# Attention scores computed transposed, the norm skewed over its tiles, and q, k and v made in halves

**Profiler page.** One profiled execution on the slowest core, in us unless ns is written; L12 is line 12 of the kernel. 1 busy time (PEld: TensorE's weight loads), 2 busy tenths in 40 slices (PEclk: granted clock), 3 DMA queues, 4 the chain that ended last, 5 costly groups with the idle time before them and its releaser, 6 DMA issues.

```text
span 4112.8 us, 50450 instructions; the slowest of 8 cores (3972.0 to 4112.8 us)
## 1 busy us (share of the span) xinstructions
PE 3143.7 (76%) x18498; PEld 1741.2 (42%) x18498; DVE 960.0 (23%) x2062; ACT 643.6 (16%) x1236; POOL 961.5 (23%) x1025
## 2 busy tenths in 40 slices
PE   1599777499645656665656799899999998996887
PEld 1344222134223333333333556565656656564333
DVE  6500111000034444444444010101111111110334
ACT  2111000001023333333332101010101101010000
POOL 1000000400100000000000555455555555552000
PEclk9999888699866767666767899999999999998998
DMA  6444322710431101010100799293995849216787
GB/s 172 108 66 70 50 41 41 104 30 36 88 75 31 33 29 35 28 38 25 39 24 17 139 192 190 66 186 82 170 205 93 165 102 200 63 42 158 214 244 233
DMA packets 313466, 403.60 MB, mean 98 GB/s; under 512 B 221792, under 2 KB 222336, under 8 KB 302992
## 3 DMA queue, kind: packets, MB, share of 16 engines
q0 software_dynamic: 195376, 234.63, 31.8%
q1 hardware_dynamic: 110944, 140.57, 11.3%
q10 hardware_dynamic: 6912, 25.17, 1.9%
HBM read 964.38 MB, written 106.99 MB: 260 GB/s over the span
## 4 chain that ended last, share of the span: by engine, by line
PE 65%; DVE 10%; issue 9%; another core or an unknown queue 7%; ACT 4%; DMA 3%; DVEq 1%; ACTq 0%; SPq 0%
PE psA L1025 13%; PE psB L1042 10%; PE psB L871 6%; PE psA L871 5%; PE psA L1042 5%; PE psB L955 5%; PE psB L943 4%; PE psA L993 4%; ACT p_sb L546 3%; DMA ct_sb<-ctxT_d 3%; PE psA L902 3%; PE psB L902 3%; DVE pT_sb L730 2%; PE psB L1070 2%
## 5 line engine op out<-in xcount | busy, mean ns | idle before, releaser
L405 POOL DMA_INDIRECT w_sb<-w_t,widx_sb x736 | 727.8, 989 | 928.9 <-PE psB L907 288.0
L1025 PE MATMUL psA<-xgT_sb,w_sb 128*128 128x256 bf16 x5888 | 692.8, 279 | 78.2 <-issue 73.8
L1025 PEld LDWEIGHTS psA<-xgT_sb,w_sb 128*128 128x128 bf16 x5888 | 586.0, 100 | 186.0 <-issue 102.8
L943 PE MATMUL psB<-cmat_sb,p_sb 128*128 128x128 bf16 x2176 | 265.1, 279 | 288.0 <-DVE p_sb L774 148.0
L546 ACT ACTIVATE p_sb<-psA,bnd_sb 128x1024 bf16<-128x1024 f32 (+7 forms) x384 | 329.1, 861 | 794.6 <-PE psA L993 401.8
L1042 PE MATMUL psB<-w_sb,hT_sb 128*128 128x512 bf16 x1952 | 438.1, 382 | 0.0
L558 ACT ACTIVATE hT_sb<-psA,b_sb 128x256 bf16<-128x256 f32 x368 | 166.2, 472 | 1312.9 <-PE psA L1025 901.8
L943 PEld LDWEIGHTS psB<-cmat_sb,p_sb 128*128 128x128 bf16 x2176 | 182.7, 121 | 370.4 <-issue 348.5
L442 POOL DMA_DIRECT2D ctxT_d<-cte_sb x64 | 35.4, 552 | 1105.3 <-DVE cte_sb L739 1060.8
L1042 PEld LDWEIGHTS psB<-w_sb,hT_sb 128*128 128x128 bf16 x1952 | 192.2, 99 | 230.8 <-issue 7.4
L993 PE MATMUL psA<-kt_sb,qh_sb 128*128 128x512 bf16 (+3 forms) x640 | 216.7, 450 | 55.9 <-ACT p_sb L546 43.2
(11 more groups left out here) (156 smaller groups left out, 2169.4 us busy)
## 6 DMA issues: line engine op xcount, KB each, us to landing
y_d<-y_sb SPq DMA_DIRECT2D x92, 512.0 KB
xt_sb<-x SPq DMA_DIRECT2D x16, 1024.0 KB, 6.2
wqk_sb<-w_qkv POOLq DMA_DIRECT2D x32, 512.0 KB, 8.8
x_sb<-x SPq DMA_DIRECT2D x16, 1024.0 KB, 16.1
out<-o_sb SPq DMA_DIRECT2D x16, 1024.0 KB, 5.5
w_sb<-w_t,widx_sb POOLq DMA_INDIRECT x736
xn_d<-xnt_sb SPq DMA_DIRECT2D x16, 512.0 KB, 7.1
qT_d<-ev_sb ACTq DMA_DIRECT2D x16, 512.0 KB, 6.4
```

The costliest lines, as they stand in the source:

```text
L405: gp.indirect_dma_start(out=dst, out_offset=None, in_=table, in_offset=bass.IndirectOffsetOnAxis(idx, 0), bounds_check=last, oob_is_err=Fa ...
L943: i = t.transpose(ps_tr3[:, at:at + 128], p_sb[:, sl:sl + 128], ident_sb)
L1025: i = t.matmul(ps_f1[n % 3], w1_sb[:, ib * E + kt * 128:ib * E + (kt + 1) * 128], xgT_view[b % 2][:, kt, :], start=(kt == 0), stop=(kt == ...
```

**Starting point.**

| what | before |
|---|---|
| time, median of 3 runs | 4121.12 us (4061.4 to 4155.7) |
| the profiled execution: its time, and the span of its slowest core | 4114.39 us, 4112.8 us |
| spans of the 8 cores | 3972.0 to 4112.8 us |
| mean granted TensorE clock, slowest core | 0.860 |
| busy share of the span: PE, DVE, ACT, POOL | 76%, 23%, 16%, 23% |
| the chain that ended last, by engine | PE 65%, DVE 10%, issue 9%, another core or an unknown queue 7%, ACT 4%, DMA 3% |

**Computes.**

```python
xn = _layernorm(x)
qkv = xn @ W_qkv + b_qkv                      # 2048 -> 3 * 2048
att = softmax(where(causal, q @ k.T / sqrt(128), -inf))
attn = (att @ v) @ W_out + b_out
probs = softmax(xn @ gate_w); top 2 of 8, renormalised, times alpha
ffn = sum over the two experts of gelu(xn @ fc1_w + fc1_b) @ fc2_w + fc2_b
out = x + attn + ffn
```

**Patch.**

- Norm: ACT makes both sums (of x and of its squares), there are three x buffers in place of two, and the transposes have four PSUM slots; a tile's variance is made one tile ahead and its transposes are copied one tile behind. The gate's matmuls run per tile.
- q, k and v: each block is made in two halves of 1024 columns, in three PSUM buffers. The q and k biases are added in ACT's copy, the v bias in a copy that DVE makes. The sums of squares of k have a PSUM buffer of their own and are issued behind the next half's matmuls. The stores move from ACT's queue to SP's.
- POOL's queue: the v weights are loaded between the q and k weights; the first heads are awaited before the first expert's fc1 weights, and the first fc2 weights are gathered before attention.
- Attention: scores are computed with keys on the partitions and 512 queries in the free dimension, in units of two key tiles. The bound enters as a matmul of one row, the exponential writes what the product with v reads, and the row sums come from a matmul with ones; the product is divided by them when it is copied out. There are no transposes and no scaling of the scores.

The core of the diff (removed lines are in the listing above):

```diff
...
+        ps_h = [psA[:, 0:1024], psA[:, 1024:2048], psB[:, 0:1024]]
+        ps_kn = psB[:, 1024:2048]
...
+        ps_s = [psA[:, 0:1024], psA[:, 1024:2048]]
+        ps_ctx = [psB[:, 0:512], psB[:, 512:1024]]
+        ps_sum = [psB[:, 1024:1536], psB[:, 1536:2048]]
...
+        units = []
+        unit_of = {}
+        for gi in range(NG):
+            g = gi % 4
+            unit_of[gi] = len(units)
+            for kt in range(0, 4 * g + 4, 2):
+                qa, qb = max(0, kt - 4 * g), max(0, kt + 1 - 4 * g)
+                units.append((gi, [(kt, qa, 0), (kt + 1, qb, (4 - qa) * 128)],
+                              (8 - qa - qb) * 128))
+        unit_of[NG] = len(units)
+        n_units = len(units)
+        ring = [("N", 0), ("N", 1)]
+        for n in range(n_units):
+            gi = units[n][0]
+            if n == unit_of[gi] and gi % 4 == 2 and gi // 4 + 1 < H:
+                ring += [("N", 2 * (gi // 4 + 1)), ("N", 2 * (gi // 4 + 1) + 1)]
+            ring.append(("S", n))
+        slot_of = {x: r % 2 for r, x in enumerate(ring)}
...
+                for jb in range(2 * H):
+                    load_wqk(jb)
+                    if 8 <= jb < 8 + NI:
+                        it = jb - 8
+                        gp.dma_start(out=wv_sb[:, it * E:(it + 1) * E],
+                                     in_=wqkv_v[:, it, 2 * E:3 * E]).then_inc(s_wv, 16)
...
+                for sl in range(2):
+                    gp.wait_ge(s_k[sl], 32)
+                    gp.wait_ge(s_q[sl], 16)
                 for c in range(16):
                     gather_w1(0, c)
...
+                for c in range(16):
+                    gather_w2(0, c)
...
+                    sc.activation(sq_sb, xt, AF.Copy,
+                                  accum_out=st12[:, c0:c0 + 1]).then_inc(sq_done, 1)
+                    sc.wait_ge(sq_done, 2 * tt + 1)
+                    sc.activation(sq_sb, xt, AF.Square,
+                                  accum_out=st12[:, c0 + 1:c0 + 2]).then_inc(sq_done, 1)
...
+                    sc.activation(ev_sb[:, (n % 4) * 1024:(n % 4 + 1) * 1024], ps_h[n % 3],
+                                  AF.Identity, bias=bqkT_sb[:, jb:jb + 1]).then_inc(qkev_done, 1)
...
+                    if n >= NPT:
+                        sc.wait_ge(pv_done, n - NPT + 1)
+                    pt = (n % NPT) * 1024
+                    sc.activation(pT_sb[:, pt:pt + width], ps_s[slot_of[("S", n)]][:, 0:width],
+                                  AF.Exp, scale=SCALE).then_inc(e_done, 1)
...
+                def variance(tt):
+                    st = stat(tt)
+                    v.wait_ge(sq_done, 2 * tt + 2)
+                    chain(v.tensor_scalar(st[2], st[0], 1.0 / E, None, ALU.mult))
+                    chain(v.tensor_mul(st[3], st[2], st[2]))
+                    chain(v.scalar_tensor_tensor(st[4], st[1], 1.0 / E, st[3],
+                                                 ALU.mult, ALU.subtract))
+                    v.tensor_scalar(st[4], st[4], EPS, None, ALU.add).then_inc(var_done, 1)
+                variance(0)
                 for tt in range(NT):
                     sl = tt % 2
+                    xt = xt_sb[:, (tt % 3) * E:(tt % 3 + 1) * E]
                     xnt = xnt_sb[:, sl * E:(sl + 1) * E]
+                    if tt + 1 < NT:
+                        variance(tt + 1)
+                    st = stat(tt)
+                    v.wait_ge(dev_done, tt + 1)
+                    chain(v.reciprocal(st[6], st[5]))
+                    v.scalar_tensor_tensor(st[7], st[2], -1.0, st[6],
+                                           ALU.mult, ALU.mult).then_inc(nb_done, 1)
+                    v.wait_ge(nb_done, tt + 1)
                     if tt >= 2:
+                        v.wait_ge(tr_done, 2 * (tt - 1))
                         v.wait_ge(s_xnsp[sl], 16 * (tt // 2))
                     v.tensor_scalar(xnt, xt, st[6], st[7], ALU.mult, ALU.add).then_inc(xn_done, 1)
+                    if tt >= 1:
+                        evict_xn(tt - 1)
+                evict_xn(NT - 1)
...
+                def max_k(m):
+                    v.wait_ge(kn_done, m + 1)
+                    v.reduce_max(knm_sb[:, m:m + 1], ps_kn, axis=AX.X).then_inc(knm_done, 1)
+                for m in range(2 * H):
+                    n = 2 * H + m
+                    esl = ev_sb[:, (n % 4) * 1024:(n % 4 + 1) * 1024]
+                    v.wait_ge(qkev_done, n + 1)
+                    if m >= 2:
+                        v.wait_ge(kn_done, m - 1)
+                    v.tensor_mul(k2_sb[:, (m % 2) * 1024:(m % 2 + 1) * 1024], esl,
+                                 esl).then_inc(k2_done, 1)
+                    if m >= 1:
+                        max_k(m - 1)
...
+                for m in range(2 * NT):
+                    n = 4 * H + m
+                    v.wait_ge(v_done, m + 1)
+                    v.wait_ge(s_spill[n % 4], 16 * (n // 4))
+                    v.tensor_add(ev_sb[:, (n % 4) * 1024:(n % 4 + 1) * 1024], ps_h[n % 3],
+                                 bv_sb[:, (m % 2) * 1024:(m % 2 + 1) * 1024]
+                                 ).then_inc(vev_done, 1)
...
+                    v.tensor_scalar(sh_row[0:1, at:at + 1024], ps_s[slot_of[("N", k)]][0:1, :],
+                                    kn2b_sb[0:1, h:h + 1], -0.5,
...
+                    rec = rec_sb[:, sl * 512:(sl + 1) * 512]
+                    v.wait_ge(pv_done, unit_of[gi + 1])
+                    if gi >= 2:
+                        v.wait_ge(cev_done, gi - 1)
+                    v.reciprocal(rec, ps_sum[sl]).then_inc(rec_done, 1)
+                    v.wait_ge(rec_done, gi + 1)
+                    if gi >= 2:
+                        v.wait_ge(s_ctxsp[sl], 16 * (gi // 2))
+                    v.tensor_mul(cte_sb[:, sl * 512:(sl + 1) * 512], ps_ctx[sl],
+                                 rec).then_inc(cev_done, 1)
...
+                square_q(0)
+                shift(0, 0)
+                shift(0, 1)
                 for gi in range(NG):
                     h, g = gi // 4, gi % 4
                     if g == 2 and h + 1 < H:
+                        square_q(h + 1)
+                        shift(h + 1, 0)
+                    if gi >= 1:
+                        evict_ctx(gi - 1)
+                    if g == 2 and h + 1 < H:
+                        shift(h + 1, 1)
+                evict_ctx(NG - 1)
...
+                def sum_k(m):
+                    t.wait_ge(k2_done, m + 1)
+                    if m >= 1:
+                        t.wait_ge(knm_done, m)
+                    else:
+                        t.wait_ge(rkc_done, 1)
+                    for nb in range(2):
+                        at = (m % 2) * 1024 + nb * 512
+                        i = t.matmul(ps_kn[:, nb * 512:(nb + 1) * 512], ones_sb,
+                                     k2_sb[:, at:at + 512], start=True, stop=True)
+                    i.then_inc(kn_done, 1)
+                for n in range(4 * H):
+                    jb, half, sl = n // 2, n % 2, (n // 2) % 2
+                    if half == 0:
+                        t.wait_ge(s_wqk[sl], 16 * (jb // 2 + 1))
+                    if n >= 3:
+                        t.wait_ge(qkev_done, n - 2)
+                    for it in range(NI):
+                        for nb in range(2):
+                            at = it * S + half * 1024 + nb * 512
+                            i = t.matmul(ps_h[n % 3][:, nb * 512:(nb + 1) * 512],
+                                         wqk_sb[:, sl * E + it * 128:sl * E + (it + 1) * 128],
+                                         xnT_sb[:, at:at + 512],
+                                         start=(it == 0), stop=(it == NI - 1))
+                    i.then_inc(qk_done, 1)
+                    if n == 1:
                         count_ranks()
+                    if n > 2 * H:
+                        sum_k(n - 1 - 2 * H)
...
+                def norms(k):
+                    h, half = k // 2, k % 2
+                    ps = ps_s[slot_of[("N", k)]]
                     t.wait_ge(q2_done, h + 1)
+                    for nb in range(2):
+                        at = half * 1024 + nb * 512
+                        i = t.matmul(ps[0:1, nb * 512:(nb + 1) * 512], ones_col[:, :],
+                                     q2_sb[:, at:at + 512], start=True, stop=True)
                     i.then_inc(qn_done, 1)
+                def scores(n):
+                    gi, kts, width = units[n]
                     h, g = gi // 4, gi % 4
                     hs = h % 2
+                    ps = ps_s[slot_of[("S", n)]]
+                    if n == unit_of[gi] and g == 0:
                         t.wait_ge(s_q[hs], 16 * (h // 2 + 1))
                         t.wait_ge(s_k[hs], 32 * (h // 2 + 1))
+                        t.wait_ge(bnd_done, 2 * h + 2)
+                    for kt, q0, col in kts:
+                        w = (4 - q0) * 128
+                        qa = hs * S + (4 * g + q0) * 128
+                        diag = kt >= 4 * g
```

(140 more changed lines are left out.)

442 lines of the change are left out of this document (115 added, 327 removed).

**Outcome.** Change in run time: -12.1%.

The changed kernel takes 3606.51 us (median of 4 runs, 3581.37 to 3677.11), against 4138.41 us of before in the same runs. The ratio is 0.8795, with a 95% interval of 0.8592 to 0.8997: faster by 12%, and 107 us above 3500, the upper end of the forecast.

The account below looks back on a forecast made before the run. Through projections and attention no engine was full; the order of waits set the time. Savings of 205 (k), 30 (biases), 45 (loads), 35 (norm) and 500 (attention) made 815 us off 4121: predicted 3300 us, range 3180 to 3500.

Parts of the forecast that it names:

- 545 us had been forecast: From v to the experts: 500 us less from attention and 45 from heads loaded ahead of the expert weights.
- k, 205 us less because the sums run beside the next half's matmuls: k stage: with three half buffers it needs 237 us in place of 442, 205 less.
- Bias matmuls, 30 us: q and v stages: bias matmuls leave them, saving about 30 us.
- Norm, 35 us: Norm at the start: skewed, it goes towards what its transfers allow, 35 us less, an estimate.
- Heads loaded ahead of the weights, 45 us: Between v and attention: loading heads before the expert weights saves about 45 of a 57 us wait.
- Four 512-column matmul steps, 1.7 us a unit: Attention: these steps cover the exponential of 1.11 us, so PE stays dense at 217 ns per 512 columns.
- I add 5 us a head for the shift and the reciprocal: Attention: 5 us around PSUM turns on top of 31 us of matmuls, 36 us a head.
- The strongest way to the other side: Clock stays at half, context groups wait 5 us for reciprocals, v weights delay 16 blocks; about 4190 us; slower: chance 0.02.
- 36 and 576: Attention: 36 us a head, and 576 us for the stretch of 16 heads.

**Why the prediction was right in its direction and wrong in its size.**

The forecast was 3300 us, with a range of 3180 to 3500; the kernel took 3606.51. The kernel became faster by two causes of like size. On the slowest core the projections took 241 us less (218 as the median of the cores), above all because the sums of squares of k no longer stand in TensorE's way: put back behind their own half they alone cost 190 us. The stretch from v to the experts took 245 us less, where attention lost its transposes and its waits on VectorE for them. There 545 us had been forecast; the rest is missing because a unit of attention (two key tiles by 512 queries) takes 2.14 us and not 1.7, TensorE's clock halves once a head, behind a wait of 4 us, and the burst of the first weights stops the engines.

- **k, 205 us less because the sums run beside the next half's matmuls: right.** The k stage fell from 442 to 235 us, 207 less, on the slowest core, and from 417 to 234 as the median of the cores. With the sums put back behind their own half, and all else left as it was, the median was 425 us: the gain is the order. That order needs the halves and the sums' own PSUM buffer, so their part in it was not tested by itself.
- **Bias matmuls, 30 us: right.** The q stage fell from 240 to 224 us and the matmuls of the v stage from 238 to 221, 33 in all.
- **Norm, 35 us: right,** 34 measured, and 32 as the median of the cores.
- **Heads loaded ahead of the weights, 45 us: moved, not gained.** The first sums of a unit's rows now start 23 us behind the last v matmul, but the 32 gathers behind those loads fill the DMA queues for 118 us, and three waits of 23 us stand in the first heads. With the gathers spread over attention the waits went and the attention stretch, from the first to the last sum of rows, fell by 40 us, to 853 from 893.4.
- **"Four 512-column matmul steps, 1.7 us a unit", so PE stays dense at 217 ns each: this step failed.** It counted columns alone. The matmul that adds the bound (the shift) to the scores has one row and the scores' 128, and each change between them adds 0.1 us: four in a unit, 2.14 us. With the shift as a matmul over 128 rows, with the same columns, a unit took 1.72 us and the stretch 731 us, 162 less. By the spacing alone, 320 units make 134 us of it; the edit also raised the clock from 0.82 to 0.94, where the forecast had full speed, and the two parts were not measured one without the other. The Trainium skill, "TensorE: Matmul & The Clock Gate", section "Step-by-step: what each phase is for", says that a weight load is pulled ahead of running matmuls when its row groups don't conflict or when it goes to the background buffer; the trace agrees where both matmuls have 128 rows (the load for the row sums begins 0.2 us into the matmuls before it), and shows no such overlap between 128 rows and one, where the load begins together with its matmul. The Trainium skill, "TensorE: Matmul & The Clock Gate", section "The mechanism", on tiles of the array, also says that loads overlap only when the row groups differ; here loads for the same 128 rows were covered, and the measurement decides.
- **"I add 5 us a head for the shift and the reciprocal": right as a wait, wrong as a cost.** No row of the kernel before stood behind the 5 us, so that it fits is partly luck: the waits were 3.98 + 0.64 + 0.63 us a head. Left out was the clock behind them: it fell to 1.2 GHz in nearly every head, for 7 to 48 us at a time, and in one head was still there some 12 us after TensorE had work again. With both halves of the shift made ahead of the reciprocal the waits for the shift fell by 56 us in all and the stretch by 124, to 769. The strongest way to the other side had named a clock at half speed, but as the state of the whole stage and not as what follows a wait; its terms, 400 us for that, 320 for reciprocals and 144 for the v weights, add up to about 4170 us and not 4190.

With these three costs taken away together the heads came 36.3 us apart and the stretch took 578 us, where the forecast had 36 and 576, and the kernel took 3242 us (one run). The forecast's model of the stage holds for that kernel; what it left out for this one was the price of a change of row count, of the clock behind a wait, and of a burst of transfers.

The gain in attention that was made, 67.3 to 53.3 us a head, was not isolated by an experiment. The traces show that the transposes (197 us busy and 212 us of waits before them in 800 us) are gone, and that PE is busy 90% of the stretch in place of 62%, at a clock of 0.82 in place of 0.69.

**What to carry to other kernels.**

Cost a stage of matmuls by the spacing that its own mix of shapes will have, not by columns alone: a matmul of one row between matmuls of 128 rows cost 0.1 us at each change, and padded to 128 rows with zeros it cost none of that and the clock came back sooner. Price a wait on TensorE's path with the slow clock behind it, which here doubled it (56 us of waits, 124 of time); so put the work that TensorE waits for ahead of long work on the same engine, as the shift ahead of the reciprocal, or the sums behind the next half. Loads brought forward must also be spread, or their wait may only move, as here from 57 us ahead of attention to three of 23 inside it.

**What the runs showed of the hardware that was not expected.**

- A change between matmuls of one row and of 128 rows cost about 0.1 us, the length of the weight load (0.09 us for one row, 0.10 for 128); between matmuls of 128 rows the load was covered, even at 0.216 us a matmul.
- After waits of nearly the same length, 3.98 and 4.29 us, the granted clock came back some 12 us after PE had work where the shift had one row, and some 3 us after where it had 128. That edit alone took the stretches at 1.2 GHz from 7 to 48 us each to 3 to 7. With the long wait gone the difference stays: with a shift of one row and no wait over 1.7 us, 3 to 6 slow stretches of 3 to 44 us were left on a core (mean clock 0.88 to 0.99). With 128 rows, and the gathers spread as well, none to 4 were left, of 3 us each (0.98 to 1.00); no wait was over 1.8 us there but for one of 3.2 and one of 3.6 on two cores. The spread alone left the clock at 0.76 to 0.85. So the row count of the shift bears on the clock; whether through the rows themselves or through the pace of the matmuls is open.
- In the k stage with its sums behind their own half, all of 128 rows, PE waited 3.47 us every 13.7 us, and the mean clock was 0.77: the 32 matmuls between took 9.38 us in place of 6.91.
- A reciprocal of 128 x 512 numbers took 3.35 us, a product of the same size 0.69. The Trainium skill, "VectorE: DVE Perf Modes", section "First, the fixed hardware budget", says that a reciprocal repeats its divide step 8 times; the runs show a ratio of 4.9 to a product that reads as many numbers from PSUM, and not the number of steps.
- With the DMA queues full, three waits of 22.5 to 23.1 us appeared that the profile can give to no engine; they went with the burst.
